# Splitting an attention tail over two more batches' steps, with the value evictions moved from ScalarE to VectorE

### What does this kernel compute?

```python
# x: (32, 112, 512), ctx: (32, 375, 512)
def xattn(x, cond):                      # 16 heads of 32
    q = qdq(x) @ qdq(wq).T + bq          # qdq: int8 fake-quantisation of each row
    k, v = split(cond @ wkv.T + bkv)
    attn = softmax(q k^T / sqrt(32))
    return qdq(attn @ v) @ qdq(wp).T + bp

x = x + xattn(layernorm(x), ctx)
h = layernorm(x)
xn = w_norm * h * rsqrt(mean(h * h) + 1e-6)
probs = softmax(xn @ w_router)           # 32 experts
w_topk, sel = top_k(probs, 4)            # at most 256 tokens to an expert
out = x + h + routed_experts(xn, w_topk, sel) + sigmoid(xn @ w_shared_gate) * shared_expert(xn)
```

### Which lines change?

The tail is split into two parts. The output projection, residual and norm (`o`, `oqT`, `wp`, ... `xn`) still belong to batch s - 1; everything from the transposed `xn` on (`xnT`, `logits`, `pos`, the routing and the scatter) now belongs to batch s - 2 and has its own semaphore, `route_full`. The loop runs one step more for it. VectorE evicts the three value projections of a batch instead of ScalarE. Every engine gets a new order within a step. VectorE, before it overwrites `xn`, now waits for TensorE's transposes of the old one. The stores of a batch are split likewise.

```diff
-            "tensor": ["ctx0", "ctx1", "o", "ctx2", "ctx3", "S0", "k2", "v0", "T0", "oqT", "S1", "T1", "wp", "T2",
-                       "k3", "S2", "T3", "PV0", "T4", "v1", "T5", "xnT", "S3", "T6", "logits", "v2", "T7", "PV1",
-                       "T8", "xqT", "k0", "pos", "T9", "q", "T10", "PV2", "T11", "k1", "qT", "PV3"],
-            "vector": ["o_sums", "ctx0", "ctx1", "o", "ctx2", "ctx3", "M0", "M1", "o_top", "o_scale", "o_inv", "k2",
-                       "LN", "M2", "M3", "wp", "x1", "ln_mv", "x1_stats", "x1_mv", "M4", "h", "M5", "xn", "k3",
-                       "x_norm", "x_top", "logits", "x_scale", "M6", "r_sum", "x_inv", "r_probs", "r_top", "r_id",
-                       "r_expert", "r_chosen", "r_mask", "M7", "p_pick", "p_slot", "p_valid", "p_row", "k0",
-                       "p_drop1", "q", "p_drop2", "p_drop3", "p_int", "k1", "qT", "p_next"],
-            "scalar": ["ctx0", "ctx1", "ctx2", "ctx3", "E0", "k2", "E1", "v0", "T0", "oqT", "T1", "E2", "E3", "T2",
-                       "k3", "T3", "E4", "rms", "E5", "T4", "PV0", "T5", "xnT", "T6", "v1", "logits", "v2", "T7",
-                       "E6", "E7", "PV1", "T8", "xqT", "k0", "T9", "T10", "T11", "PV2", "k1", "qT", "PV3"],
-            "gpsimd": ["o", "o_int", "x_res", "ln_mv", "x1_mv", "rms", "x_int", "base", "q", "scatter"],
+            "tensor": ["ctx0", "o", "ctx1", "S0", "ctx2", "xnT", "ctx3", "logits", "v0", "T0", "S1", "pos", "T1",
+                       "v1", "T2", "k3", "T3", "S2", "PV0", "T4", "k0", "T5", "k2", "oqT", "T6", "S3", "PV1", "T7",
+                       "xqT", "wp", "T8", "v2", "T9", "q", "T10", "k1", "T11", "PV2", "qT", "PV3"],
+            "vector": ["o_sums", "ctx0", "o", "ctx1", "M0", "ctx2", "ctx3", "logits", "M1", "r_sum", "r_probs", "LN",
+                       "r_top", "r_id", "r_expert", "r_chosen", "r_mask", "v0", "o_top", "M2", "ln_mv", "p_pick",
+                       "M3", "v1", "o_scale", "x_norm", "o_inv", "x_top", "x_scale", "M4", "M5", "p_slot", "k3", "k0",
+                       "p_valid", "x_inv", "M6", "k2", "p_row", "M7", "p_drop1", "p_drop2", "wp", "x1", "x1_stats",
+                       "v2", "p_drop3", "x1_mv", "q", "h", "xn", "k1", "p_int", "p_next", "qT"],
+            "scalar": ["ctx0", "ctx1", "ctx2", "xnT", "ctx3", "E0", "logits", "E1", "T0", "T1", "E2", "T2", "E3",
+                       "k3", "T3", "T4", "PV0", "E4", "k0", "E5", "T5", "oqT", "T6", "k2", "PV1", "T7", "E6", "xqT",
+                       "T8", "E7", "T9", "T10", "rms", "k1", "T11", "PV2", "qT", "PV3"],
+            "gpsimd": ["o", "ln_mv", "o_int", "x_int", "x_res", "x1_mv", "q", "rms", "base", "scatter"],
         }
         PREP_TURNS = {"xqT", "q", "qT"} | {f"ctx{i}" for i in range(DC)} | {f"k{i}" for i in range(NG)} | {f"v{i}" for i in range(KM)}
         PREP = PREP_TURNS | {"LN", "ln_mv", "x_norm", "x_top", "x_scale", "x_inv", "x_int"}
         ATTEND = {f"{n}{i}" for n, count in (("S", NG), ("M", H // 2), ("E", H // 2), ("T", NG * KM), ("PV", NG)) for i in range(count)}
-        TAIL_TURNS = ["o", "oqT", "wp", "xnT", "logits", "pos"]
-        NTT = len(TAIL_TURNS)
+        TAIL_TURNS, ROUTE_TURNS = ["o", "oqT", "wp"], ["xnT", "logits", "pos"]
+        ROUTE = set(ROUTE_TURNS) | {"r_sum", "r_probs", "r_top", "r_id", "r_expert", "r_chosen", "r_mask", "p_pick", "p_slot", "p_valid",
+                                    "p_row", "p_drop1", "p_drop2", "p_drop3", "p_int", "p_next", "scatter"}
         TURNS = [n for n in ORDER["tensor"] if n in PREP_TURNS]
         SPLIT = [t for t in TURNS if t[0] == "k" or t[:3] == "ctx" or t == "qT"]
         NT, NS = len(TURNS), len(SPLIT)
-        TAIL_BANK = [n for n in ORDER["tensor"] if n in TAIL_TURNS or n[:2] == "PV"]
+        TAIL_BANK = [n for n in ORDER["tensor"] if n not in PREP_TURNS and n[0] not in "ST"]
+        SHIFT = {"prep": 1, "attend": 0, "tail": -1, "route": -2}
+
+        def kind(name):
+            return "prep" if name in PREP else "attend" if name in ATTEND else "route" if name in ROUTE else "tail"
 
         def steps(eng, order, stage, tail_bank_free=None):
 
 
             def step(s, k, parts):
                 for name in order:
-                    if name in PREP:
-                        if "prep" in parts:
-                            stage(name, s + 1, 1 - k)
-                    elif name in ATTEND:
-                        if "attend" in parts:
-                            if tail_bank_free and name in TAIL_BANK:
-                                tail_bank_free(name, s, parts)
-                            stage(name, s, k)
-                    elif "tail" in parts:
+                    if kind(name) in parts:
                         if tail_bank_free and name in TAIL_BANK:
                             tail_bank_free(name, s, parts)
-                        stage(name, s - 1, 1 - k)
+                        shift = SHIFT[kind(name)]
+                        stage(name, s + shift, (k + shift) % 2)
             step(-1, 1, ("prep",))
             step(0, 0, ("prep", "attend"))
-            with eng.Fori(0, (B - 2) // 2) as i:
+            step(1, 1, ("prep", "attend", "tail"))
+            step(2, 0, ("prep", "attend", "tail", "route"))
+            with eng.Fori(0, (B - 4) // 2) as i:
                 for k in range(2):
-                    step(i * 2 + (1 + k), 1 - k, ("prep", "attend", "tail"))
-            step(B - 1, (B - 1) % 2, ("attend", "tail"))
-            step(B, B % 2, ("tail",))
+                    step(i * 2 + (3 + k), 1 - k, ("prep", "attend", "tail", "route"))
+            step(B - 1, (B - 1) % 2, ("attend", "tail", "route"))
+            step(B, B % 2, ("tail", "route"))
+            step(B + 1, (B + 1) % 2, ("route",))
...
-            for m in range(KM):
-                bank, done, _ = turn(f"v{m}", b)
-                eng.wait_ge(prep_done[bank], done + 1)
+            vs = [t for t in TURNS if t[0] == "v"]
+            for bank in range(2):
+                of_bank = [t for t in vs if turn(t, b)[0] == bank]
+                if of_bank:
+                    eng.wait_ge(prep_done[bank], turn(of_bank[-1], b)[1] + 1)
 
         def tail_count(name, b):
-            return b * NTT + (TAIL_TURNS.index(name) + 1)
+            return b * len(TAIL_TURNS) + (TAIL_TURNS.index(name) + 1)
+
+        def route_count(name, b):
+            return b * len(ROUTE_TURNS) + (ROUTE_TURNS.index(name) + 1)
...
 
-                def store(b):
+                def store_rows(b):
                     rows = bass.ds(b * N, N)
                     settled(sp, base_ready, b + 1)
                     sp.dma_start(dr.base[rows, :], base[:, :]).then_inc(base_stored, 16)
                     settled(sp, xn_ready, b + 1)
                     sp.dma_start(dr.xn[rows, :], xn[:, :]).then_inc(xn_stored, 16)
+
+                def store_route(b):
+                    rows = bass.ds(b * N, N)
                     settled(sp, xnT_ready, b + 1)
                     sp.dma_start(dr.xnT.rearrange("(c p) t -> p c t", p=P)[:, :, rows], xnT[:, :, :]).then_inc(xnT_stored, 16)
                     settled(sp, route_ready, b + 1)
...
+                with sp.Fori(1, B - 3) as i:
                     load(i + 3)
                     load_residual(i + 1)
-                    store(i)
+                    store_route(i - 1)
+                    store_rows(i)
                 for b in range(B - 3, B):
                     if b + 1 < B:
                         load_residual(b + 1)
-                    store(b)
+                    store_route(b - 1)
+                    store_rows(b)
+                store_route(B - 1)
...
+                        if not isinstance(b, int) or b > 0:
+                            dve.wait_ge(route_full, route_count("xnT", b - 1))
...
-                        last.then_inc(tail_full, 1)
+                        last.then_inc(route_full, 1)
...
-                    here = [n for n in TAIL_BANK if ("attend" if n[:2] == "PV" else "tail") in parts]
+                    here = [n for n in TAIL_BANK if kind(n) in parts]
                     at = here.index(name)
                     if at:
-                        bank_read(here[at - 1], s)
+                        bank_read(here[at - 1], s + SHIFT[kind(here[at - 1])])
                     else:
-                        tails = [n for n in TAIL_BANK if n[:2] != "PV"]
-                        bank_read(tails[-1], s - 1)
-                        bank_read(f"PV{NG - 1}", s - 1)
+                        for group in ("attend", "tail", "route"):
+                            last = [n for n in TAIL_BANK if kind(n) == group][-1]
+                            bank_read(last, s - 1 + SHIFT[group])
 
                 steps(pe, ORDER["tensor"], stage, tail_bank_free)
 
```

(40 more changed lines are left out.)

### What does the profiler show before the change?

How to read it: one execution, slowest core, us unless ns; L and a number is a source line. 1 busy time by engine, 2 the same in 40 slices (tenths; PEclk the granted TensorE clock), 3 DMA queues, 4 the chain that set the end, 5 groups by cost and what they waited for, 6 DMA issues and landing times. The chain is left out here.

```text
span 2388.1 us, 49230 instructions
## 1 busy us (share of the span) xinstructions
PE 2230.5 (93%) x16404; PEld 1875.9 (79%) x16404; DVE 1331.3 (56%) x2759; ACT 1139.4 (48%) x2692; POOL 1034.3 (43%) x1062
## 2 busy tenths in 40 slices
PE   4999999999999999999963999999989999999999
PEld 3787887788877878877843999999867877877877
DVE  3466666666666666666643776767553233233333
ACT  2566666666666666666632666666431011011010
POOL 0134434434334344344332222222166855856857
PEclk9999999999999999999956999999989999999999
DMA  3121211211211112112104776767732132231221
GB/s 115 38 66 32 64 56 41 64 46 50 64 38 58 64 32 64 63 33 64 37 27 147 241 243 230 253 226 249 281 115 85 56 106 71 70 101 51 95 71 53
DMA packets 154191, 230.74 MB, mean 97 GB/s; under 512 B 52432, under 2 KB 85200, under 8 KB 154160
## 3 DMA queue, kind: packets, MB, share of 16 engines
q1 hardware_dynamic: 135984, 184.13, 23.1%
q0 software_dynamic: 18176, 46.21, 6.6%
HBM read 183.93 MB, written 46.36 MB: 96 GB/s over the span
## 5 line engine op out<-in xcount | busy, mean ns | idle before, releaser
L1292 ACT ACTIVATE sact_g<-g_ps 128x512 f32<-128x512 f32 x77 | 46.2, 599 | 564.6 <-PE u_ps L1240 564.6
L742 PE MATMUL prep_ps<-ctxT,wkvT 128*128 128x376 f32 x1536 | 296.6, 342 | 18.4 <-DVE ctxT L502 17.5
L707 ACT ACTIVATE probs<-s_ps,neg_max 112x375 f32<-112x375 f32 x512 | 287.3, 577 | 51.7 <-DVE neg_max L547 51.7
L742 PE MATMUL prep_ps<-wkvT,ctxT 128*125 128x512 f32 x1152 | 287.8, 399 | 0.0
L547 DVE TENSOR_REDUCE neg_max<-s_ps 112x2 f32<-112x750 f32 x256 | 233.1, 932 | 97.1 <-PE s_ps L796 97.1
L742 PEld LDWEIGHTS prep_ps<-ctxT,wkvT 128*128 128x128 f32 x1536 | 259.6, 190 | 29.0 <-DVE ctxT L502 26.8
L714 ACT ACTIVATE pT<-pt_ps 125x448 f32<-125x448 f32 x384 | 211.1, 550 | 142.4 <-PE pt_ps L805 142.4
L1317 DVE TENSOR_TENSOR sprod<-sact_g,u_ps 128x512 f32<-128x512 f32 x77 | 53.0, 688 | 402.4 <-ACT sact_g L1292 402.4
L805 PEld LDWEIGHTS pt_ps<-ident,probs 112*125 112x125 f32 x1536 | 206.5, 192 | 79.3 <-ACT pT L714 45.5
L805 PE MATMUL pt_ps<-ident,probs 112*125 112x112 f32 x1536 | 257.7, 291 | 7.0 <-ACT probs L707 3.4
L1240 PE MATMUL g_ps<-sxT,sgate 128*128 128x512 f32 x924 | 224.3, 392 | 23.0 <-DVE sxT L1310 23.0
(11 more groups left out here) (181 smaller groups left out, 3964.1 us busy)
## 6 DMA issues: line engine op xcount, KB each, us to landing
ctx_in<-in_ctx_dram SPq DMA_DIRECT2D x32, 750.0 KB
gate_in<-in_L_ffn_w_gate_dram SPq DMA_DIRECT2D x32, 704.0 KB, 4.6
up_in<-in_L_ffn_w_up_dram SPq DMA_DIRECT2D x32, 704.0 KB, 6.1
down_in<-in_L_ffn_w_down_dram SPq DMA_DIRECT2D x32, 512.0 KB, 6.9
expert_rows<-y SPq DMA_DIRECT2D x32, 512.0 KB, 2.7
x_in<-in_x_dram SPq DMA_DIRECT2D x32, 224.0 KB, 2.5
x_res<-in_x_dram SPq DMA_DIRECT2D x32, 224.0 KB, 8.5
base_rows<-base SPq DMA_DIRECT2D x32, 224.0 KB, 3.4
```

The lines of the kernel that those rows point to most:

```text
L707: act.activation(probs[:, c % 2, head % HG, 0:M], s_ps[0:N, head % HG, 0:M], ACT.Exp, bias=neg_max[:, head:head + 1], accum_out=sums[k][:, ...
L742: done = nc.tensor.matmul(out, left[i], right[j], start=first and n == 0, stop=last and n == 2)
```

### How long did it take before?

| what | value |
|---|---|
| median of three runs | 2390.95 us |
| the profiled execution: its time, its span | 2389.9 us, 2388.1 us |
| mean granted TensorE clock | 0.976 |
| share of the span: PE, PEld, DVE, ACT, POOL | 93%, 79%, 56%, 48%, 43% |
| 480 to 760 us (280 us), busy: PE, DVE, ACT, POOL | 272.38, 186.35, 188.26, 114.35 us |
| 1200 to 1260 us (60 us), busy: PE, DVE, ACT, POOL | 34.12, 25.07, 20.70, 22.04 us |

### What happened to the run time?

The edit hardly moved the run time (+0.42%).

The changed kernel takes 2400.47 us (median; 2399.15 to 2402.69) beside 2391.0 us before (2389.56 to 2391.63). The ratio is 1.0042, with a 95% interval of 1.0029 to 1.0055: 0.4% slower, where 2382 us and a gain had been forecast, though inside the range of 2362 to 2408 us.

What follows compares the result with a forecast made beforehand. TensorE was taken to bound the loop, with only gaps to win: -15 us in the loop + 6 us at the end = -9 us, 2382 us, 8 times in 10 between 2362 and 2408 us.

Steps and rivals of the forecast that it cites:

- What bounds the loop: Loop over the batches: TensorE bounds it, busy 272.38 of 280 us at full granted clock; only its gaps can be won.
- All three old gaps go: TensorE's order in the loop: the new order covers three named waits, about 1.1 us a step, 34 us over 31 steps.
- T11 and PV2 cover k1's low part before ctx0: Start of a step on TensorE: T11 and PV2 between k1 and ctx0 cover the 5.5 us wait (19 times in 700 us).
- New gaps of 0.6 us a step: TensorE waiting for VectorE's in-order work before v0 and before ctx1: 0.6 us of new gaps a step.
- 1.8 us of value copies on VectorE: Three value copies added to VectorE, 595 ns each on ScalarE, about 1.8 us a step; room for them on average.
- 6 us at the end: After the loop: the last batch's route gets its own step, less a shorter last attend step; 6 us net cost.
- -15 us in the loop: Loop over the batches: about 1.1 us a step won less 0.6 us of new gaps, leaving 0.5 us, 15 us in all.
- The rival named as the strongest: In the loop: VectorE's late low parts hold TensorE 1.5 us a step, giving 2409 us; chance of slower 0.28.

### Why was the prediction wrong?

**The main cause.** GpSimd's new order puts the addition of base (x plus h) directly behind rms, and so beside VectorE's xn, which waits for rms. VectorE's xn then takes 1.67 to 1.76 us in place of 0.75. It stands ahead of k1's low part, which frees the PSUM bank that ctx0 of the next step needs, and TensorE waits 0.94 us there in every step, where it had waited 0.29. With nothing changed but base put a step later, away from xn, xn took 0.75 us, that wait went, the step fell from 36.64 to 35.71 us, and the time from 2400.47 to 2375.28 us, a ratio of 0.9936 (0.992 to 0.9953) to the kernel before. Without this collision the change is a gain. A second cause is pos, which waits 0.43 us a step for the router's mask: with pos alone put behind T1 the kernel took 2388.72 us, a ratio of 0.9995 (0.9985 to 1.0005).

The Trainium skill, page "SBUF — State Buffer", section "Who interferes with whom", says that a VectorE instruction with two inputs in SBUF contends with a GpSimd instruction that reads SBUF. The trace agrees for xn, which reads h and norm_row there: 0.75 us alone, 1.67 to 1.76 beside base, which reads x and h there.

**What bounds the loop: right.** TensorE was said to bound it, with only gaps to win. Where one gap was taken away and nothing put in its place, the step fell by about the gap: by 0.93 us for one of 0.94, with base a step later, and by 0.44 for one of 0.43 us, with pos put behind T1.

**All three old gaps go: two of them did.** About 1.1 us a step was named: the first k turn behind the low part of ctx (0.54), the third ctx transpose behind the first's low part (0.26), and ctx0 behind the low part of the last k turn, k1 (0.29). The first two are gone after the change. The third was the step that failed.

**T11 and PV2 cover k1's low part before ctx0: the step that failed.** This wait was to go, and it grew to 0.94 us. The two turns would have covered it: with xn at 0.75 us it does not occur. The cover was judged with VectorE's durations in the old neighbourhood, and GpSimd's new order, a single line of the diff, was not read against VectorE's. The trace before had the price: in its last two steps, where base ran beside it, xn took 1.74 us.

**New gaps of 0.6 us a step: mis-sized and misplaced.** They came to 0.91 us, 0.48 for the logits behind xnT and 0.43 for pos behind the mask, and with ctx0's the named gaps are 1.85 us a step where 0.6 had been forecast. The prediction looked for them where VectorE's ctx low parts hold v0 and where qT's low part holds ctx1. The two new ones were there to be found: in the new order only ctx3 stands between xnT's transposes and the logits, and only v0, T0 and S1 between the logits, which start the router's chain, and pos. On that chain e_probs took 1.01 us beside GpSimd's o and 0.24 before the change, so part of the mask's wait is probably a collision again; no run took that one away alone.

**A gain that was missed.** The named gaps grew by 0.76 us a step (1.85 less 1.09), yet the step grew by only 0.25. The other 0.51 us was won where no wait of TensorE's matmuls was named. The weight loads of TensorE, before and then after, 300 to 1000 us, show where:

```profile
PEld pt_ps L805 <- ACT pT L714: 29.5, 136, 0.3
```

```profile
PEld pt_ps L822 <- ACT pT L731: 4.4, 19, 0.2
```

The transposes of the probabilities used to wait for ScalarE's eviction of the ones before. In the new order more of them have S or a k turn between them. From start to start the twelve of them take 5.46 us a step instead of 5.98. TensorE's busy time counts such stretching as work: a step of the same products has 34.8 us of it now and had 35.3. The values' move off ScalarE is not what brought this: with the values back on ScalarE the transposes took 5.52 us, and the same wait 5.5 us in all.

**1.8 us of value copies on VectorE: mis-sized, and harmless.** The three copies take 0.69 us each, so 2.1 us a step. With them put back on ScalarE the kernel took 2404.27 us, a ratio of 1.0051 (1.0034 to 1.0068) where the changed kernel has 1.0042 (1.0029 to 1.0055): no difference that can be told.

**6 us at the end: right in size, partly by luck.** It was counted as a longer route less a shorter last attend step. From the last batch's o to the experts' first transposes it is 6.16 us longer, 54.42 for 48.26, but the last attend step got only 0.2 us shorter (39.54 for 39.75 us). The route of the batch before stands in the way of the last batch's tail. GpSimd's o waits until four scatter issues are through, VectorE's o_top until the mask is done, as the timeline of GpSimd and VectorE shows:

```profile
1248.75 0.94 POOL L508 DMA_INDIRECT slot_tokens<-token_i,scatter_i  x1 [0.30 <-issue]
1249.71 1.29 POOL L487 TENSOR_TENSOR o<-o,bv_row 112x512 f32<-112x512 f32 x1
```

```profile
1253.67 0.37 DVE L647 TENSOR_REDUCE mask<-chosen 112x32 bf16<-112x128 f32 x1
1253.95 0.68 DVE L584 TENSOR_REDUCE o_max<-o 112x1 f32<-112x512 f32 x1
```

That is 1.9 us from TensorE's o to GpSimd's more than before, and 2.9 us from there to o_max. The other 1.4 us is before the last casts, which wait for the scatter of the batch before. Nothing was run for this part; it is read from the traces.

**The sum.** Forecast: -15 us in the loop, +6 at the end. Measured: +7.0 in the thirty steps, -2.5 at the start, which may be no more than the start of one execution, -0.2 in the last attend step, +6.2 at the end, +2.0 behind it, which was not followed up. The rival named as the strongest, VectorE's late low parts holding TensorE for 1.5 us a step and a time of 2409 us, had the right engine and the right sign, but neither the collision nor the router's waits.

### What carries over to other kernels?

When an order of engines changes, read each engine's new order against the others' for pairs that now run at the same time, GpSimd's elementwise work against VectorE's in the first place, and size a chain with the durations that those neighbours give. Such a collision is itself in no list of waits: it shows as a longer duration of an instruction whose shape is unchanged, and it may stand already somewhere in the trace before. A cure by moving the neighbour is worth checking for what it meets next, as the same addition, measured against the best of its three places (a step of 35.71 us), cost 0.93 us a step beside xn and 1.83 right ahead of GpSimd's o, of which about 0.5 was a lower TensorE clock behind the longer waits.

### What did the runs show of the hardware that was not expected?

In these traces a very small VectorE operation was held for longer than one GpSimd operation lasts. e_probs writes 32 values a partition and takes 0.24 us by itself; beside GpSimd's o it took 1.01 us, and with base and o back to back 2.16 us, while base and o took 1.30 and 1.28 us, about what they always take. VectorE lost the whole time and GpSimd next to none. The Trainium skill, page "SBUF — State Buffer", section "Who interferes with whom", lists `tensor_scalar` among the operations that can contend with GpSimd when their operands meet the conditions of a two-port mode; e_probs is a `tensor_scalar`, and its times here agree.
